# Another unit for half of the token part, and ScalarE's reads of the convolution's first two inputs half a unit earlier in its queue

## The diff under test

The first quarter of the tokens of each of jobs 1 and 2 goes from unit 11 to unit 5, on TensorE in front of the first gate and on ScalarE to the odd slot; its place in the order of PSUM slots goes with it, from between the two halves of the normalisation to ahead of the gates. In every job ScalarE's read of the convolution's input 0 goes from the even slot of unit 15 to the odd slot of unit 14, and that of input 1 from the odd to the even slot of unit 15. TensorE's order for the convolution stays.

```diff
--- before.py
+++ after.py
@@ -49,13 +49,12 @@
 
     def preparation(jj, tokens):
 
-        first = norm[:2] + tokens[:1] + norm[2:]
-        steps = first + conv + ["xp", "dt0", "dt1"] + tokens[1:] + ["dt2", "dt3"]
+        steps = norm + conv + ["xp", "dt0", "dt1"] + tokens + ["dt2", "dt3"]
         return [(name, 4 if name in tokens else jj) for name in steps]
 
     def tokens_of(jj, more):
 
-        return [f"t{jj - 1}0", f"t{jj - 1}1"] if jj in (1, 2) and more else []
+        return [f"t{jj - 1}1"] if jj in (1, 2) and more else []
 
     def one_job(jj, more):
 
@@ -63,6 +62,7 @@
         keys += [("o0", jj - 1), ("o1", jj - 1)]
         keys += [("tmean", 4)] if jj == 3 and more else []
         keys += [("m0", 3), ("m1", 3)] if jj == 4 else []
+        keys += [(f"t{jj - 1}0", 4)] if jj in (1, 2) and more else []
         gates = [(name, jj) for name in gates_of_job]
         if jj == 3 and more:
             gates = gates[:1] + [("tvar", 4)] + gates[1:]
@@ -865,7 +865,7 @@
                 if jj == 4 and u == norm_at(jj) + 4:
                     gain_and_bias(g, jj + 1)
                 if u == CONV_AT + 1:
-                    conv_input(g, jj + 1, 0)
+                    conv_input(g, jj + 1, 1)
                 if u in (CONV_AT + 3, CONV_AT + 4):
                     conv_output(g, jj + 1, u - CONV_AT - 3)
                 if u in (CONV_AT + 5, CONV_AT + 6):
@@ -897,12 +897,12 @@
                     return
                 if u == norm_at(jj) + 1:
                     centred(g, jj + 1, 0)
-                if jj in (1, 2) and not is_final(g) and u == 11:
+                if jj in (1, 2) and not is_final(g) and u == 5:
                     tokens(g, 4, jj - 1, 0)
                 if jj != 4 and u == norm_at(jj) + 4:
                     gain_and_bias(g, jj + 1)
-                if u == CONV_AT + 1:
-                    conv_input(g, jj + 1, 1)
+                if u == CONV_AT:
+                    conv_input(g, jj + 1, 0)
                 if u == silu_at(jj)[1]:
                     conv_silu(g, jj + 1)
                 if u == CONV_AT + 11:
@@ -1308,14 +1308,14 @@
                         variance("tok", g, 4)
                     if jj == 4 and u in (5, 6):
                         merge(g, u - 5)
+                    if jj in (1, 2) and not is_final(g) and u == 5:
+                        tokens(g, 4, jj - 1, 0)
                     if gates_at(jj) <= u < gates_at(jj) + CI:
                         gate(g, jj, u - gates_at(jj))
                     if last:
                         continue
                     if u in (norm_at(jj), norm_at(jj) + 1):
                         centre(g, jj + 1, [u - norm_at(jj)])
-                    if jj in (1, 2) and not is_final(g) and u == 11:
-                        tokens(g, 4, jj - 1, 0)
                     if u == norm_at(jj) + 2:
                         variance("job", g, jj + 1)
                     step = u - CONV_AT
```

## What the kernel has to compute

```python
def _L0_tok_ref(geom, W, b):
    bias = jnp.einsum('bijf,hf->bijh', geom, W) + b
    return bias.mean(-1)

def _mamba_block(x, in_w, conv_w, conv_b, A_log, xd_w, xB_w, xC_w, dtp_w, dtp_b, D, out_w, g, b):
    res = x
    xn = _layer_norm(x, g, b)
    xs, z = jnp.split(xn @ in_w, 2, axis=-1)
    xc = causal depthwise convolution of xs over 4 tokens
    xc = jax.nn.silu(xc + conv_b)
    delta = jax.nn.softplus(xc @ xd_w @ dtp_w + dtp_b)
    Bm, Cm = xc @ xB_w, xc @ xC_w
    A = -jnp.exp(A_log)                          # 16 states for each of 512 channels
    h_t = exp(delta_t * A) * h_(t-1) + delta_t * xc_t * Bm_t
    y = sum over states of h_t * Cm_t, + D * xc
    return y * jax.nn.silu(z) @ out_w + res

h = _L0_tok_ref(x, W, b); h = concatenate([cls_tok, h])
u = layernorm(h)
fwd = blk(blk(u, 0), 1)
bwd = blk(blk(u[:, ::-1], 2), 3)[:, ::-1]
h = h + concatenate([fwd, bwd]) @ merge_w
# then a mixture of experts, one attention and a routed MLP (not touched)
```

## Baseline

| | |
|---|---|
| time, median of 3 runs | 10189.29 us (10188.9 to 10202.66) |
| time of the profiled execution, and its span | 10188.56 us, 10186.8 us |
| TensorE: matmul, busy | 8303.1 us (82%) |
| VectorE, busy | 8072.5 us (79%) |
| ScalarE, busy | 5908.9 us (58%) |
| GpSimd, busy | 7033.7 us (69%) |
| mean granted TensorE clock | 0.884 of full speed |

### Profiler output for the unedited kernel

The page is one execution under the profiler, slowest core; times in us unless marked ns, Lnnn a source line. Parts: engine busy times, 40 slices in busy tenths (PEclk is TensorE's granted clock), DMA queues, the critical chain, the costliest instruction groups (busy, mean ns, idle before and its releaser), DMA issues. The chain is left out here.

```text
span 10186.8 us, 153042 instructions
## 1 busy us (share of the span) xinstructions
PE 8303.1 (82%) x42776; PEld 6791.3 (67%) x42776; DVE 8072.5 (79%) x10482; ACT 5908.9 (58%) x9234; POOL 7033.7 (69%) x7227
## 2 busy tenths in 40 slices
PE   5888878787878788878888878787878776999998
PEld 4666666666666666666666666666666664777776
DVE  4999989898989898989898989898989993333332
ACT  4666666666666666666666666666666662544443
POOL 4888888888888888888888888888888882000000
PEclk8888888888888888888888888888888887999999
DMA  3222222222222222222222222222222220000000
GB/s 95 96 91 100 94 100 93 97 96 98 95 99 88 98 94 98 94 100 94 85 92 85 93 98 96 98 96 94 98 96 98 94 84 24 11 12 8 12 9 10
DMA packets 414835, 818.80 MB, mean 80 GB/s; under 512 B 148918, under 2 KB 194138, under 8 KB 414042
## 3 DMA queue, kind: packets, MB, share of 16 engines
q1 hardware_dynamic: 410328, 806.69, 23.2%
q10 hardware_dynamic: 3714, 2.89, 0.1%
HBM read 783.16 MB, written 26.30 MB: 79 GB/s over the span
## 5 line engine op out<-in xcount | busy, mean ns | idle before, releaser
L787 ACT ACTIVATE decay<-delta,neg_a 128x512 f32<-128x512 f32 x4096 | 2801.1, 688 | 2429.4 <-DVE h_ps L991 1119.7
L548 POOL TENSOR_TENSOR bu<-b_all,u_buf 128x512 f32<-128x512 f32 x3072 | 3573.6, 1189 | 110.4 <-DVE h_ps L991 107.1
L991 DVE TENSOR_TENSOR_SCAN h_ps<-decay,bu 128x512 f32<-128x512 f32 x2304 | 2776.8, 1222 | 594.6 <-ACT decay L787 504.8
L1249 PE MATMUL y_ps<-ident,ch 128*128 128x128 f32 x16384 | 2492.1, 301 | 555.5 <-DVE ch L1011 450.1
L1249 PEld LDWEIGHTS y_ps<-ident,ch 128*128 128x128 f32 x16384 | 2115.3, 155 | 935.5 <-DVE ch L1011 618.6
L560 POOL TENSOR_TENSOR ch<-ch,c_all 128x512 f32<-128x512 f32 x1024 | 1326.4, 1295 | 1036.5 <-DVE ch L991 868.8
L1011 DVE TENSOR_TENSOR ch<-h_ps,c_all 128x512 f32<-128x512 f32 x3072 | 1975.8, 670 | 0.0
L1134 PE MATMUL w_ps<-xn,in_w 128*128 128x257 f32 x4096 | 1123.2, 422 | 179.1 <-ACT xn L676 61.1
L551 POOL TENSOR_TENSOR bu<-b_all,u_buf 128x514 f32<-128x514 f32 x1024 | 1252.3, 1244 | 12.7 <-DVE h_ps L991 12.3
L995 DVE TENSOR_TENSOR_SCAN h_ps<-decay,bu 128x256 f32<-128x256 f32 x1536 | 1048.3, 737 | 62.8 <-POOL bu L551 38.2
L1134 PEld LDWEIGHTS w_ps<-xn,in_w 128*128 128x128 f32 x4096 | 829.8, 213 | 357.3 <-issue 67.2
(11 more groups left out here) (262 smaller groups left out, 11466.9 us busy)
## 6 DMA issues: line engine op xcount, KB each, us to landing
b_all<-bc_dram SPq DMA_DIRECT2D x512, 514.0 KB, 6.5
c_all<-bc_dram SPq DMA_DIRECT2D x512, 514.0 KB, 7.5
in_w<-in_L_attn_in_w SPq DMA_DIRECT2D x64, 1024.0 KB, 5.0
diag_store<-diag_dram SPq DMA_DIRECT2D x256, 256.0 KB, 3.5
x_in<-in_x SPq DMA_DIRECT2D x128, 256.0 KB, 3.8
out_w<-in_L_attn_out_w SPq DMA_DIRECT2D x64, 512.0 KB, 3.9
skip_diag<-skip_dram SPq DMA_DIRECT2D x64, 256.0 KB, 4.1
h_mid<-h_cur SPq DMA_DIRECT2D x32, 257.0 KB, 2.1
```

The lines of the kernel that those rows point to most:

```text
L548: pool.tensor_tensor(bu[:, s % NBU, 0:NB * L].rearrange("p (b t) -> p b t", b=NB), b_all[:, n // NU, n % NU, :, 1:], u_buf[:, c % 2, :, 1: ...
L787: func(decay[:, s % NDP, :].rearrange("p (b t) -> p b t", b=NB), delta[:, c, :, 1:S], ACT.Exp, scale=neg_a[:, k, c, n:n + 1]).then_inc(dec ...
L991: dve.tensor_tensor_scan(h, decay[:, s % NDP, :], bu[:, s % NBU, 0:NB * L], 0.0, ALU.mult, ALU.add).then_inc(scan_done, 1)
L1249: last = pe.matmul(y_ps[:, k, :], ch[:, s % NPR, k * P:(k + 1) * P], ident[:, :], is_transpose=True, start=False, stop=(n == NST - 1 and k ...
```

## A guess before measuring

The prediction took VectorE's scans to set the pace in the state-space phase, standing mostly for late decays from ScalarE. Its terms, -120 + 36 + 29 = -55 us, gave 10134 us, range 10075 to 10180 us.

## Timing with the edit

The edit hardly moved the run time (-0.48%).

The changed kernel takes 10145.06 us (median of 5 runs, 10137.58 to 10147.55) against 10189.29 us before (median of 5 runs too, 10188.9 to 10202.66). The medians differ by 44 us. The ratio, which is taken over all runs, is 0.9952 with a 95% interval of 0.994 to 0.9963: faster by about half a per cent.

What follows compares the result with a forecast made beforehand.

Steps and rivals of the forecast that it cites:

- The old place of the tokens: Unit 11 of two jobs in four: VectorE's 4.35 us wait removed, about 4 us on average, 30 times, -120 us.
- The new place: Unit 5, token part ahead of the gates: next decay 1.3 us late, about 1.2 us lost per job, 30 times, +36 us.
- the step that summed only the jobs that hold tokens: State-space phase: tokens counted in two of four jobs, 30 times, -120 us at unit 11 and +36 us at unit 5.
- The moved reads: Convolution inputs: reading sooner frees nothing, a decay comes 0.9 us late; 0.35 us in 48 jobs, 0.8 us in 15, +29 us.

## Looking back

### Why the prediction was right on the whole, and which term was not

**The main cause.** A token part that stood in ScalarE's queue in the middle of the normalisation held the decays that VectorE's scans need. Moving it ahead of the gates, alone, takes the kernel to 10153.88 us, 0.9957 of before; the two moved reads alone make it 10226.11 us, 1.003 of before. The tokens are the whole gain. The prediction named this mechanism, put 10134 us with a range of 10075 to 10180 us, and the kernel took 10145.06 us.

**The old place of the tokens, said to be worth 4 us in each of 30 jobs: held.** In the timeline before, VectorE stood 3.08 and 1.27 us behind it; after the move, its waits at units 12 and 13 of job 1 fall from 5.0 to 0.3 us in all, and in job 2 from 3.7 to 1.0 us.

**The new place, said to cost 1.2 us a job: held.** VectorE stands 0.29 and 0.91 us at unit 7, behind ScalarE's stand of 3.29 us for the token part and its two reads of the gates, which come 4 us late. With a quarter of the token matmuls and the rest left out, that wait is gone and the kernel takes 10094.12 us. The 51 us are more than the 36 us that 30 times 1.2 us give; the rest lies mainly in job 1, where 0.5 us of waits at unit 16 and 0.3 us at unit 27 went too and VectorE's work itself took 0.6 us less. Why was not taken apart.

**What failed: the step that summed only the jobs that hold tokens.** It gave -120 + 36 = -84 us for the token move, and the move alone measured -42 us. Jobs 1 and 2, of the four jobs in each group, gained 3.36 and 1.92 us, about the 5.6 us per group that were forecast; but job 4, of which nothing was moved, became 1.96 us longer and job 3 0.37 us, 35 us in 15 groups. The prediction took TensorE's speed in every other place as fixed, and so put the effect on jobs 3 and 4 at nothing. It isn't fixed: TensorE stands 3.33 us for ScalarE at unit 11 of job 4 in both kernels, but the four matmuls behind it ran at a granted clock of 1.00 before and of 0.51 after (19 matmuls against 11 in the same 3.40 us), and VectorE stood 6.1 us there instead of 4.3. With the token part moved alone the granted clock there was 0.55 and VectorE stood 5.9 us. In the whole change with that stand filled by repeated matmuls the stretch was at 1.00 again, job 4 2.41 us shorter and the kernel at 10098.69 us, 0.9913 of before; the same filling in the kernel before, where the clock was up already, gave 1.0001. So at unit 13 of job 4 the clock is the cause and not the order of slots or of ScalarE's queue. The filling was tried on the whole change and not on the token move alone, and job 3's 0.37 us had no such test. The Trainium skill, page "TensorE: Matmul & The Clock Gate", section "What's actually happening", says that a gate sets the array's clock from how busy TensorE has been recently; this case's rows agree, and they show also that the same stand can cost the clock or not. What the traces leave open is the rule by which the same 3.33 us did not lower it before: the two kernels reach this place at different times after earlier stretches at either level, and no run varied that alone.

**The moved reads, said to cost 29 us: right alone, wrong in the sum.** Alone they cost 30 us (10226.11 against 10196.02 us). The reason given holds too: ScalarE was already waiting for TensorE at both reads, so reading sooner only puts a decay behind the wait; in job 4, where the inputs come late, the scans were 1.35 and 1.67 us late. The split was off: 0.8 us was forecast for job 4, and putting its two reads back made it 1.37 us shorter (133.90 from 135.27 us), putting back all reads 1.15 us (134.12 us); for jobs 1 to 3, 0.35 us each was forecast, and they changed by -0.77, 0.39 and 0.28 us. On top of the token move the reads cost nothing (10145.06 with them, 10153.88 without, whose intervals overlap), and neither did job 4's two reads by themselves (10144.22 us without them): what they cost in job 4 other jobs gave back, job 3 most of all (128.92 against 129.79 and 130.02 us). In job 3 TensorE computed the two inputs in 4.86 us instead of 5.74 us. That this is the clock's low stretches falling elsewhere is read from the traces, where they move with each change (in job 3 one lies 60.0 to 66.8 us after its start before, and 61.4 to 64.8 us in the changed kernel). That it can do so without any edit shows in the kernel with the reads moved alone: its job 4 takes 135.0 and 133.4 us in turn with the same instructions, and where the stretch 69 to 72 us after the start of a long one ran at a granted clock of 0.50 (8 matmuls in 3.00 us), the short one had 0.99 there (18 matmuls). For job 3 it was not tested by a run of its own.

The total came out near because two errors offset each other: a return of 35 us that was not foreseen, and a cost of 29 us that did not add.

### What to carry to other kernels

In a queue that works in order, price a piece of side work by how long the queue stands for its input and by what stands behind it: the same 3.9 us of TensorE's work cost VectorE over 4 us at one unit and 1.2 us at another, where ScalarE would have idled anyway. Reading a result earlier in the queue is worth nothing when the reader already waits for it, and costs what it then holds back. When a change shortens one repeated stage, compare the lengths of the stages that it doesn't touch, with the granted clock beside them, before adding up, and look for stands of TensorE just ahead of critical matmuls: filling one with repeated work gave about as much (46 us in the medians) as the whole change did (44 us).

### What the runs showed of the hardware

The same stretch of the same program, four matmuls behind a stand of 3.33 us, ran at a granted clock of 1.00 in one kernel and at 0.51 (1.2 GHz) in another, and did so in every job 4 of each. Edits elsewhere in the loop, even of the place of two reads of ScalarE, moved the low stretches: unit 13 of job 4 held 4.3 us of VectorE's waits in the kernel before, and 5.8 to 6.1 us in the changed kernel and four others, the two with the repeated matmuls aside. Within one execution of one kernel, the one with the reads moved alone, the same job took 135.0 and 133.4 us in turn, with a granted clock of 0.50 and 0.99 in one of its stretches. Six repeated matmuls in each group, of no use for the result, made the changed kernel 46 us faster in the medians, and in the kernel with the full clock at that place they made no difference (10194.48 against 10192.38 us).
